# Macaron block on eight cores: norm maxima one unit earlier, first streams ahead of the last stores, x of FFN 1 transposed by DMA, layer norm output on ScalarE

## The diff under test

Four parts. (1) VectorE takes the norm maximum of unit u-2, not u-3, behind the evacuation of unit u; the bias of the exponential is computed one unit earlier. (2) The first two stream loads are issued behind the store of tile 30, ahead of that of tile 31. (3) The quantised x of FFN 1 is transposed by DMA from SBUF to SBUF; TensorE's transposes and ScalarE's evacuations are gone, and FFN 1 uses eight PSUM banks in turn, not six. (4) ScalarE writes y1ln and the negative mean; VectorE gives it the scale and the bias, and its small operations are put together in another way.

```diff
-                y.wait_ge(v_yln, t + 1)
+                y.wait_ge(a_yln, t + 1)
...
+            def trans_x(t):
+                y.wait_ge(a_xq, t + 1)
+                if t >= 2:
+                    y.wait_ge(p_ffn, 4 * (t - 2) + 4)
+                y.dma_start_transpose(out=xqTb[t % 2][:, :, :], in_=xqb[t % 2][:, :]).then_inc(l_trx[t % 2], 16)
+
+            def load_stream(m):
+                t5 = m % 8
+                if m < 8:
+
+                    y.wait_ge(l_ylT[0], 16 * (2 * t5 + 2))
+                    y.wait_ge(l_ylT[1], 16 * (2 * t5 + 2))
+                if m == 1:
+
+                    y.wait_ge(p_ffn, 4 * NT)
+                    y.wait_ge(v_y1, 4 * NT)
+                    y.wait_ge(l_wqst, 64)
+                if m >= 3:
+                    y.wait_ge(p_u, NU * ((m - 3) // 8) + UIDX[("v", 3, (m - 3) % 8)] + 1)
+                y.dma_start(ylstr[m % 3].ap().rearrange("p q c n -> p q (c n)"),
+                            s_ylT[4 * t5:4 * t5 + 4, :, :].rearrange("q p f -> p q f")).then_inc(l_str[m % 3], 16)
+
...
+            trans_x(0)
+            trans_x(1)
...
-                if t >= 1:
+                if t >= 1 and t + 1 < NT:
+                    trans_x(t + 1)
+                if t == NT - 1:
+                    store_y1(t - 1)
+                    load_stream(0)
+                    load_stream(1)
+                elif t >= 1:
                     store_y1(t - 1)
...
-            for m in range(11):
+            for m in range(2, 11):
...
-            def transposes(call, src):
-                for hf in range(2):
-                    if call >= 1:
-
-                        e.wait_ge(a_tr, 2 * call - 1 + hf)
-                    for kk in range(8):
-                        ic = hf * 8 + kk
-                        mm = e.transpose(trb[hf][:, kk * 128:(kk + 1) * 128], src[:, ic * 128:(ic + 1) * 128],
-                                         identb[:, :])
-                    mm.then_inc(p_tr, 1)
-
-            def trans_x(t):
-                e.wait_ge(a_xq, t + 1)
-                transposes(call_x(t), xqb[t % 2])
...
             def ffn_chunk(t, oc):
                 n = 4 * t + oc
                 if oc == 0:
-                    e.wait_ge(a_tr, 2 * call_x(t) + 2)
-                if n >= 6:
-                    e.wait_ge(v_y1, n - 5)
+                    e.wait_ge(l_trx[t % 2], 16 * (t // 2 + 1))
+                if n >= 8:
+                    e.wait_ge(v_y1, n - 7)
                 for ic in range(NIC):
-                    mm = e.matmul(bank(n % 6), xqTb[t % 2][:, ic, :], wq[:, ic, oc * 512:(oc + 1) * 512],
+                    mm = e.matmul(bank(n % 8), xqTb[t % 2][:, ic, :], wq[:, ic, oc * 512:(oc + 1) * 512],
                                   start=(ic == 0), stop=(ic == NIC - 1))
                 mm.then_inc(p_ffn, 1)
 
...
-                if t + 1 < NT:
-                    trans_x(t + 1)
...
                     if n >= 2:
                         e.wait_ge(v_ev, n - 1)
+                    else:
+                        e.wait_ge(v_y1, 4 * NT - 1 + n)
...
+                a.activation(out=negm[:, :], in_=mv[:, 0:1], func=AF.Copy, scale=-1.0).then_inc(a_negm, 1)
+                a.wait_ge(a_negm, t + 1)
...
-            def evac(call, dst):
-                for hf in range(2):
-                    a.wait_ge(p_tr, 2 * call + hf + 1)
-                    a.copy(dst[:, hf * 8:(hf + 1) * 8, :].rearrange("p c n -> p (c n)"), trb[hf]).then_inc(a_tr, 1)
-
-            def evac_x(t):
-                if t >= 2:
-                    a.wait_ge(p_ffn, 4 * (t - 2) + 4)
-                evac(call_x(t), xqTb[t % 2].ap())
...
+            def yln_of(t):
+                b = t % 2
+                a.wait_ge(v_nb, t + 1)
+                if t >= 2:
+                    a.wait_ge(l_tr, 16 * (t - 1))
+                a.activation(out=y1ln[b][:, :], in_=y1b[b][:, :], func=AF.Identity, scale=inv2[b][:, 0:1],
+                             bias=nb2[b][:, 0:1]).then_inc(a_yln, 1)
...
                     sig_of(t + 2)
                 sig2_of(t - 1)
-                if t + 1 < NT:
-                    evac_x(t + 1)
+                yln_of(t - 1)
...
-                    if hg + 1 < NHG and s == min(NS - 1, DONE_AT[NORMED[-1] + 3] + 3):
+                    if hg + 1 < NHG and s == min(NS - 1, DONE_AT[NORMED[-1] + 2] + 3):
...
-                seq(v.bn_aggr(mv[:, :], bn6.ap().rearrange("p a b -> p (a b)")))
-                v.tensor_scalar(out=negm[:, :], in0=mv[:, 0:1], scalar1=-1.0, scalar2=None,
-                                op0=ALU.mult).then_inc(v_mean, 1)
+                v.bn_aggr(mv[:, :], bn6.ap().rearrange("p a b -> p (a b)")).then_inc(v_mean, 1)
...
-                seq(v.tensor_scalar(out=st_a[:, :], in0=st_am[:, :], scalar1=st_inv[:, 0:1], scalar2=1e-8,
+                seq(v.tensor_scalar(out=st_a[:, :], in0=sig1[:, :], scalar1=1e-8, scalar2=st_am[:, 0:1],
                                     op0=ALU.mult, op1=ALU.max))
-                seq(v.reciprocal(st_ra[:, :], st_a[:, :]))
-                seq(v.tensor_scalar(out=st_g[:, :], in0=st_ra[:, :], scalar1=127.0, scalar2=st_inv[:, 0:1],
-                                    op0=ALU.mult, op1=ALU.mult))
+                seq(v.tensor_scalar(out=st_ra[:, :], in0=st_a[:, :], scalar1=1.0 / 127.0, scalar2=None,
+                                    op0=ALU.mult))
+                seq(v.reciprocal(st_g[:, :], st_ra[:, :]))
 
...
-                seq(v.tensor_mul(st_stb[t % 4][:, :], st_a[:, :], wscB[:, :]))
+                seq(v.scalar_tensor_tensor(out=st_stb[t % 4][:, :], in0=st_a[:, :], scalar=st_inv[:, 0:1],
+                                           in1=wscB[:, :], op0=ALU.mult, op1=ALU.mult))
...
-                    v.wait_ge(a_sq, t - 1)
+                    v.wait_ge(a_yln, t - 1)
                 c = slice(oc * 512, (oc + 1) * 512)
-                v.scalar_tensor_tensor(out=y1b[b][:, c], in0=bank((4 * t + oc) % 6), scalar=st_stb[t % 4][:, 0:1],
+                v.scalar_tensor_tensor(out=y1b[b][:, c], in0=bank((4 * t + oc) % 8), scalar=st_stb[t % 4][:, 0:1],
                                        in1=xbuf[t % 5][:, c], op0=ALU.mult, op1=ALU.add,
                                        accum_out=sum4[b][:, oc:oc + 1]).then_inc(v_y1, 1)
 
...
-                seq(v.reduce_sum(st_cs[:, :], sum4[b][:, :], axis=AX.X))
-                seq(v.tensor_scalar(out=mean2[b][:, :], in0=st_cs[:, :], scalar1=1.0 / D, scalar2=None, op0=ALU.mult))
-                seq(v.tensor_mul(st_msq[:, :], mean2[b][:, :], mean2[b][:, :]))
+                if t >= 2:
+                    v.wait_ge(a_yln, t - 1)
+                seq(v.reduce_sum(cs2[b][:, :], sum4[b][:, :], axis=AX.X))
+                seq(v.tensor_scalar(out=st_msq[:, :], in0=cs2[b][:, :], scalar1=cs2[b][:, 0:1],
+                                    scalar2=1.0 / (D * D), op0=ALU.mult, op1=ALU.mult))
...
-            def yln_of(t):
+            def scale2_of(t):
                 b = t % 2
                 v.wait_ge(a_sig2, t + 1)
-                seq(v.reciprocal(inv2[:, :], sig2[:, :]))
-                if t >= 2:
-                    v.wait_ge(l_tr, 16 * (t - 1))
-                v.tensor_scalar(out=y1ln[b][:, :], in0=y1b[b][:, :], scalar1=mean2[b][:, 0:1], scalar2=inv2[:, 0:1],
-                                op0=ALU.subtract, op1=ALU.mult).then_inc(v_yln, 1)
+                seq(v.reciprocal(inv2[b][:, :], sig2[:, :]))
+                v.tensor_scalar(out=nb2[b][:, :], in0=cs2[b][:, :], scalar1=inv2[b][:, 0:1], scalar2=-1.0 / D,
+                                op0=ALU.mult, op1=ALU.mult).then_inc(v_nb, 1)
 
             for n in range(1, NIC, 2):
                 sl = sum_slot(n)
...
                 evacuate(hg, u)
-                if u - 3 in NORMED:
-                    norm_max(hg, NORMED.index(u - 3))
-                    if u - 3 == NORMED[-1]:
+                if u - 2 in NORMED:
+                    norm_max(hg, NORMED.index(u - 2))
+                    if u - 2 == NORMED[-1]:
                         norm_product(hg)
```

More of the change, by code:

```diff
@@ L31 @@
 MAGIC = 12582912.0
-def call_x(t):
-    return t
 def load_order(n):
@@ L129, in build @@
         l_tr = sem("l_tr")
+        l_trx = [sem("l_trx0"), sem("l_trx1")]
         l_ylT = [sem("l_ylT0"), sem("l_ylT1")]
@@ L152, in build @@
         v_var2 = sem("v_var2")
-        v_yln = sem("v_yln")
+        v_nb = sem("v_nb")
         v_ev = sem("v_ev")
@@ L167, in build @@
         a_xq = sem("a_xq")
-        a_tr = sem("a_tr")
         a_sq = sem("a_sq")
         a_sig2 = sem("a_sig2")
+        a_negm = sem("a_negm")
+        a_yln = sem("a_yln")
         a_nsq = sem("a_nsq")
@@ L179, in build @@
         p_wsum = sem("p_wsum")
-        p_tr = sem("p_tr")
         p_ffn = sem("p_ffn")
@@ L209, in build @@
         sq2 = [vec(f"sq2_{i}") for i in range(2)]
-        mean2 = [vec(f"mean2_{i}") for i in range(2)]
-        var2, sig2, inv2 = vec("var2"), vec("sig2"), vec("inv2")
+        cs2 = [vec(f"cs2_{i}") for i in range(2)]
```

(65 more changed lines are left out.)

## What the kernel has to compute

```python
def _layernorm(x, axis=-1, eps=1e-5):
    m = jnp.mean(x, axis=axis, keepdims=True)
    v = jnp.var(x, axis=axis, keepdims=True)
    return (x - m) / jnp.sqrt(v + eps)
...
    def _L0_ffn_ref(x, weight):                      # weight 2048 x 2048
        w_scale = jnp.maximum(jnp.mean(jnp.abs(weight)), 1e-06)
        w_quant = jnp.clip(_ste_round(weight / w_scale), -1.0, 1.0)
        a_scale = jnp.clip(jnp.max(jnp.abs(x), axis=-1, keepdims=True), 1e-08, None)
        x_quant = jnp.clip(_ste_round(x * (127.0 / a_scale)), -127.0, 127.0)
        return jnp.einsum('bsi,oi->bso', x_quant, w_quant) * (w_scale * (a_scale / 127.0))
...
    # x: (4, 4096, 2048) float32; _L0_attn_ref: causal attention, 16 heads of 128, four projections
    x = x + 0.5 * _L0_ffn_ref(_layernorm(x, axis=-1), L0_ffn_weight)
    x = x + _L0_attn_ref(_layernorm(x, axis=-1), L0_attn_wq, L0_attn_wk, L0_attn_wv, L0_attn_wo)
    x = x + 0.5 * _L0_ffn_ref(_layernorm(x, axis=-1), L0_ffn_weight)
    return x
```

## Where the time went without the edit

| | |
|---|---|
| time, median of 3 runs | 3021.7 us (3019.08 to 3021.88) |
| the profiled execution's own time | 3021.18 us |
| its span on the slowest core | 3019.6 us (cores 3010.7 to 3019.6) |
| TensorE (PE) matmuls | 2628.4 us busy, 87% of the span |
| VectorE (DVE) | 1168.9 us, 39% |
| ScalarE (ACT) | 1277.1 us, 42% |
| 200 to 400 us, in FFN 1: TensorE, VectorE, ScalarE busy | 189.7, 153.6, 103.0 of 200 us |
| the same stretch: share of the DMA engines | 0.72 and 0.68 in its halves |
| 620 to 640 us, behind FFN 1: TensorE busy | 0.00 of 20 us |
| mean granted TensorE clock, slowest core | 0.977 |

### Profiler output for the unedited kernel

One profiled execution on the slowest core, in us unless ns is written; L12 is line 12 of the kernel. 1 busy time (PEld: TensorE's weight loads), 2 busy tenths in 40 slices (PEclk: granted clock), 3 DMA queues, 4 the chain that ended last, 5 costly groups with the idle time before them and its releaser, 6 DMA issues.

```text
span 3019.6 us, 53068 instructions; the slowest of 8 cores (3010.7 to 3019.6 us)
## 1 busy us (share of the span) xinstructions
PE 2628.4 (87%) x17298; PEld 1529.0 (51%) x17602; DVE 1168.9 (39%) x2556; ACT 1277.1 (42%) x1841; POOL 31.2 (1%) x33
## 2 busy tenths in 40 slices
PE   0799999948988888989988988988988978999999
PEld 0344444424556655655655655655655654444444
DVE  4777777612232232232232222222222221544443
ACT  3654545400144545544544544544544558211111
POOL 0000000000000000000000000000000000000000
PEclk9999999979999999999999999999999999999999
DMA  7887767371442351252251351261212147443431
GB/s 251 182 224 198 206 158 219 98 165 65 144 95 66 112 103 61 89 101 75 102 105 60 116 105 60 88 133 61 88 64 86 63 69 205 122 112 105 126 105 70
DMA packets 259211, 351.63 MB, mean 116 GB/s; under 512 B 137600, under 2 KB 203152, under 8 KB 246160
## 3 DMA queue, kind: packets, MB, share of 16 engines
q1 hardware_dynamic: 207008, 314.60, 33.6%
q0 software_dynamic: 51952, 33.63, 8.6%
HBM read 281.16 MB, written 67.11 MB: 115 GB/s over the span
## 4 chain that ended last, share of the span: by engine, by line
PE 69%; DVE 14%; issue 9%; ACT 4%; DMA 2%; SPq 1%; DVEq 1%; ACTq 0%
PE ps L505 23%; PE ps L502 15%; PE ps L545 8%; PE ps L583 7%; PE ps L597 7%; PE ps L530 6%; DVE nmx L929 3%; ACT Pt L733 2%; DVE bn L781 2%; DVE st_am L791 2%; PE ps L519 2%; DVE y1b L816 2%; PE ps L460 1%; DVE xmA L802 1%; DMA stage<-wfT 1%
## 5 line engine op out<-in xcount | busy, mean ns | idle before, releaser
L733 ACT ACTIVATE Pt<-ps,negc 128x512 bf16<-128x512 f32 (+3 forms) x1280 | 783.3, 624 | 830.0 <-PE ps L530 775.0
L502 PE MATMUL ps<-wv_sl,ylstr 128*128 128x256 bf16 x4096 | 613.4, 275 | 27.9 <-DVE nmx L929 25.9
L505 PE MATMUL ps<-ylstr,wk_sl 128*128 128x512 bf16 x2048 | 582.3, 388 | 45.4 <-DMA ylstr<-s_ylT 40.0
L545 PE MATMUL ps<-Vh,Pt 128*128 128x129 bf16 x4352 | 462.1, 222 | 50.5 <-DVE Pt L955 26.3
L545 PEld LDWEIGHTS ps<-Vh,Pt 128*128 128x128 bf16 x4352 | 338.6, 98 | 237.2 <-issue 93.3
L460 PE MATMUL ps<-wq,xqTb 128*128 128x512 bf16 x1937 | 434.6, 380 | 6.7 <-ACT xqTb L636 1.8
L502 PEld LDWEIGHTS ps<-wv_sl,ylstr 128*128 128x128 bf16 x4096 | 383.6, 99 | 84.2 <-issue 2.4
L530 PE MATMUL ps<-Qt,Kt 128*128 128x512 bf16 (+3 forms) x1098 | 380.0, 346 | 0.6
L460 PEld LDWEIGHTS ps<-wq,xqTb 128*128 128x128 bf16 x1984 | 191.2, 98 | 239.1 <-issue 19.3
L505 PEld LDWEIGHTS ps<-ylstr,wk_sl 128*128 128x128 bf16 x2048 | 189.0, 100 | 197.3 <-issue 53.5
L505 PE MATMUL ps<-ylstr,wq_sl 128*128 128x512 bf16 x1024 | 287.0, 379 | 2.0
(11 more groups left out here) (94 smaller groups left out, 1774.4 us busy)
## 6 DMA issues: line engine op xcount, KB each, us to landing
ylstr<-s_ylT SPq DMA_DIRECT2D x64, 2048.0 KB, 8.6
xbuf<-x SPq DMA_DIRECT2D x32, 1024.0 KB, 8.1
stage<-wfT SPq DMA_DIRECT2D x20, 1024.0 KB, 28.8
s_y1own<-y1b SPq DMA_DIRECT2D x16, 1024.0 KB, 11.2
s_ylT<-ylnT SPq DMA_DIRECT2D x32, 512.0 KB, 2.9
ybuf<-s_y1own SPq DMA_DIRECT2D x16, 1024.0 KB, 4.8
y_out<-ybuf SPq DMA_DIRECT2D x16, 1024.0 KB, 4.3
wk_sl<-wkT POOLq DMA_DIRECT2D x8, 1024.0 KB, 19.1
```

What stands on the lines that cost most here:

```text
L502: mm = e.matmul(pbank[n % 2][:, 0:256], ylstr[m % 3][:, j, ic, :], wsl[st]["v"][:, ic, :], start=(ic == 0), stop=(ic == NIC - 1))
L505: mm = e.matmul(pbank[n % 2], wsl[st][kind][:, ic, j * 128:(j + 1) * 128], ylstr[m % 3][:, :, ic, :], start=(ic == 0), stop=(ic == NIC - 1))
L545: mm = e.matmul(obank[:, li // 2, li % 2, :], Pt[g % 4][:, li * 128:(li + 1) * 128], Vh[hg % 2][:, kt, dc, :], start=(s in FIRST and li % ...
L733: a.activation(out=Pt[g % 4][:, off:512], in_=Sps[g % 3][:, off:512], func=AF.Exp, bias=negc[hg % 2][:, dc:dc + 1]).then_inc(a_exp, 1)
```

## Expected

TensorE, busy 87% of the span, was taken to bound the kernel, its waits being most of the possible gain: 3021.7 - 150 - 33 - 32 = 2807 us, with a little for DMA 2810 us, range 2775 to 2860.

## On the chip

The edit saved 8.5% of the run time.

The changed kernel takes 2767.6 us against 3021.8 us: the ratio is 0.9154, with a 95% interval of 0.9143 to 0.9165. That is 254 us less; the forecast was 2810 us, and the range ended at 2775 us. The profiled execution after has a span of 2763.8 us on its slowest core (before 3019.6 us).

A forecast was written before the change was run, and what follows sets the result against it.

The forecast's parts named there:

- 90% of the booked waits, -150 us: TensorE's waits for norm maxima, 166.6 us: 90% goes when maxima are taken one unit earlier, the rest becoming other waits; -150 us.
- The stream at the end of FFN 1, -33 us: End of FFN 1, TensorE idle 40.0 us: first stream issued behind tile 30's store lands some 6 us after the last matmul; -33 us.
- The loop of FFN 1, -32 us: FFN 1 tiles, set by VectorE: 15.68 us a tile falls by 1.1 us to 14.6 us, over 29 tiles; -32 us.
- a little for DMA: FFN 1: added transposes press on DMA engines busy 0.7 of the time, perhaps some microseconds; sum raised from 2807 to 2810 us.
- The rival that was named: FFN 1 x transposes queue, 29 tiles 2 us longer each (+58 us); maxima waits become mask waits: 3047 us; slower given 0.03.

## Review

### Why the prediction was right in direction and too small

- **The main cause of the outcome.** The kernel is faster because TensorE no longer waits for the norm maxima. The kernel before with this part alone took 219 us less (2799.9 us against 3018.6 us), of the 254 us of the whole change. The spacing of the head groups fell from 234.7 to 207.0 us in that run, and to 207.1 us with the whole change.

- **The step that failed: 90% of the booked waits, -150 us.** The prediction took TensorE's 166.6 us of waits for maxima and cut them by 10%, since some idle time would turn into waits for masks and exponentials. The mechanism was right and the size wrong, and the sign of the correction too: 219 us measured. Most of it is in the seven groups whose attention runs together with projections; some 26 us are in the projections of the first group, which run alone. In a stretch over them before (1635 us) and the same one after (1440 us) TensorE has 163.2 us less idle time and 31.9 us less busy time. The idle time is 144.0 us of booked waits for maxima, 11.7 us of waits of the value matmuls, which fell from 25.3 to 13.6 us where more was expected, and 7.5 us that the trace books to neither. The busy time is nearly all granted clock: the stretches below full speed add up to 30.7 us before and to nothing after (profiled cores). This split is read from the traces; only its sum was tested by a run.

- **Why the waits cost clock.** At the border of two groups, in the trace before, TensorE was busy 1.70 of 5 us and then ran one stretch of 5 us at 0.53 of full speed. Some 25 us later it waited 1.6 and 2.16 us for maxima alone, and the next 5 us ran at 0.66. Both falls came at each of the six borders in that stretch. With the bias of the exponential late again but the maxima early, the waits at the borders came back (26.5 us, the longest 4.3 us), but only 5 us of lost clock at two of the six borders, and the kernel took 9 us more. So the larger part of the lost clock came and went with the waits for maxima. I had expected 42 us of that run, and that was wrong. Why the clock falls at some of the borders and not at others stays open.

- **The stream at the end of FFN 1, -33 us: right within 3 us.** The idle time ahead of the first projection fell from 40.0 to 9.9 us. No run isolates this part, but in the kernel with the norm part alone that wait is still 37.6 us.

- **The loop of FFN 1, -32 us: wrong, -6 us measured.** The period of one tile was right where nothing disturbs it: 14.36 us against 14.6 predicted and 15.68 before. What was mis-sized is "a little for DMA", for which the sum had 3 us. Two parts of the change pull against each other here. The layer norm output on ScalarE gives some 26 us: the loop takes 490.6 us with the norm part alone, and 464.9 us with everything changed but the transposes of x. The transposes by DMA cost 20 us of it again, 484.8 us. The kernel with everything changed but the transposes (and so with six PSUM banks in turn, not eight) took 2747.1 us, 19 us less than the changed one. TensorE waits 39.9 us for transposes of x, among them 17.9 us at once in the first tiles; four tiles in a row beside the stores of the quantised weight take 18.0 us each in the mean, with 11.4 to 11.9 us in the issue of one transpose behind a 2 MB store and a 1 MB load. From 220 to 400 us the hardware queue alone keeps the DMA engines busy 92.5% of the time; before it was 69.7%. The transposes are what fills them: from 300 to 400 us the engines are busy 0.92 of the time with them and 0.66 with the transposes back on TensorE. Behind the long waits the granted clock falls as well, to 0.89 from 110 to 200 us and 0.91 from 400 to 500 us; the prediction had no term for that. There was little to win against it. VectorE's own loop needs 14.36 us a tile, and TensorE with its transposes 14.71 us (13.81 us for the matmuls, 0.90 us for the transposes; the prediction had 14.1 us for TensorE without them). So the DMA transposes can win 0.35 us a tile, 11 us over 31.

- **What the sum owes to luck.** The forecast is off by 42 us because errors cancel in part: 69 us too little for the maxima, 23 us too much for the loop of FFN 1 with its 3 us for DMA, and 3 us too much for the stream.

- **Two smaller findings in FFN 1.** Moving the weight loads of group 0 out of the first tiles cut the longest wait from 17.9 to 7.7 us and changed the time by nothing (2765.2 us), as the waits came up again where the loads went. Cutting the four 2 MB stores into eight of 1 MB, spread over tiles 16 to 23, gave 14 us (2751.5 us), though waits of up to 3.0 us stayed among them.

- **The rival that was named** (transposes that queue in FFN 1, and waits for maxima that only turn into waits for masks, 3047 us) was right in one of its two steps: the queueing came, and ate most of FFN 1's gain, though a tile took 15.64 us in the mean and not 2 us more than before; the waits for masks didn't come.

### What to carry to other kernels

A booked wait that repeats on the bottleneck engine can cost more than the trace books for it. Where the granted clock of the stretch is under 1.00, count the clock that comes back as well: here 166.6 us booked were worth 219 us. Before work goes from a compute engine to the DMA engines, look at their share in the busiest stretch and at the large transfers in the same queue. Here the share was 0.7 before and over 0.9 after, and 0.35 us of possible gain a tile was outweighed by waits. Price each part of a change by its own bound, since one of four parts made 219 of 254 us here and another cost 19 us.

### What the runs showed of the hardware

Landing times after, in FFN 1 from 220 to 400 us (KB each, median us from issue to landing):

```profile
s_ylT<-ylnT SPq DMA_DIRECT2D x13, 512.0 KB, 3.2
ylnT<-y1ln SPq DMA_TRANSPOSE x13, 6.7
xqTb<-xqb SPq DMA_TRANSPOSE x13, 8.0
```

A DMA transpose of 512 KB of bf16 within SBUF took 6.7 to 8.0 us (medians), a plain store of as many bytes to DRAM 3.2 us in the same stretch. The Trainium skill (Advanced Engine Details and Errata, section "X-Bar Transpose (TRN2)") says that transposing DMAs on this chip are as fast as plain ones. This trace doesn't agree: they take over twice as long here, and the shortest of the 30 transposes of x that SyncE issued in the loop took 4.4 us; the measurement decides. No run times a plain copy within SBUF, so how much of the difference is the transposing itself isn't shown. Unexpected was also that the issue itself holds the queue: 1.7 us at the least, 5.7 us in the median of these 30, and 11.55 us for one transpose behind a 2 MB store and a 1 MB load; SyncE's next issue came only when it had ended.
